# Row 0 of a two-layer graph network: load order, block 0 as float32 products, opening products of zeros

## The chip, the core and the metric

The kernel runs on one core of a Trainium2 chip. Its engines are TensorE (PE in the profile, with its weight loads as PEld), VectorE (DVE), ScalarE (ACT), GpSimd (POOL) and SyncE (SP, which issues DMAs). The metric is the device time of one execution in microseconds; the figure quoted for a kernel is the median of its runs.

## The reference

`x` is 8192x128, `adj` is 8192x8192, both float32. Per row the result is a layer norm of x plus a two-layer graph network:

```python
h = relu(adj @ (x @ W1) + b1)
h = relu(adj @ (h @ W2) + b2)
x = layernorm(x + h, axis=-1)          # eps 1e-5
```

## The kernel before

The host hands over adj transposed and cut into 16x16 blocks of 512x512; each block is two **chunks** of 128 x 2 x 512 (512 KB). `x_t` is x transposed, cut into 16 blocks of 128x512 (256 KB). Call y = x @ W1 and z = h @ W2. All sums are kept transposed: 128 features on the partitions, 512 nodes in the free dimension.

A chunk is normally **split**: ACT rounds it to float32r (`a_hi`, L292), DVE subtracts to get the rest (`a_lo`, L363), and TensorE makes three products per 128 rows (L500: y_lo with a_hi, L502: y_hi with a_hi, L504: y_hi with a_lo), six per chunk. y and z are split in the same way (y: L296 and L367). Where a chunk is **native**, TensorE multiplies it unsplit as float32 (L494); before the change this is so only for the first chunk of each row of the closing stage. A float32 product shows up as two instructions in the profile.

The program is a list of chunks, `plan.chunks`, made by `Plan`. All engines walk that list, each with its own hand-written order of waits. Rows 0 to 15 of the adjacency each run over 16 blocks for layer one; from row 2 on, chunks also feed layer two, and a closing stage does the rest with the layer norm. Row 0 differs from the other rows in that y is made along the way: `sum_y(kb)` (L508 to L513) multiplies x's block kb with W1 in four products into the PSUM bank `small[kb % 2]`, ACT rounds it (`round_y`), DVE makes the rest (`rest_of_y`), and the two chunks of block kb follow. Before the loop TensorE does `sum_y(0)` and `sum_y(1)`, and after block kb's second chunk `sum_y(kb + 2)`.

All loads are issued by SP, in one queue (L262 to L279): w1, x blocks 0 and 1, chunk 0, then w2, b1, b2 and the identity, x block 2, chunk 1, and from there on two chunks to one block of x. Chunks go to one of nine slots (`a_raw`, `RAW = 9`), whose memory `a_lo` shares; chunks 0 to 3 (blocks 0 and 1 of row 0) go instead to `z_place`, where a later phase finds them again. The load of chunk n waits until chunk n - 9 has been used by TensorE (`a_used`, L242). `make_h1(0)`, in row 1, is the first that needs w2 and the biases.

`h1` is a 128x512 buffer that layer one's result passes through (L379); `z_raw` holds the unsplit z for the closing stage's native chunks.

Of the kernel before, what the change touches and what calls it, by code (L numbers as in the profile page):

```python
# [11 lines left out]
P = 128  # L12
D = 128
BLOCK = 512
TILES = BLOCK // P
HALF = 2
CHUNKS = TILES // HALF
RAW = 9
HI = 4
GROUP = 2  # L20
ALIGN = 32
ALONE = 2
EPS = 1e-5

# [36 lines left out]
class Plan:  # L61


    def __init__(self, blocks):
        self.blocks = blocks
        self.chunks, self.row_begins = [], []
        for r in range(blocks):
            phase, j = r // GROUP, r % GROUP
            self.row_begins.append(len(self.chunks))
            for kind, q, kb in row_plan(phase, blocks):  # L70
                of = GROUP * q + j if kind == AGAIN else r
                sums = {LAYER1: [("one", r)], FUSED: [("one", r), ("two", r)],
                        AGAIN: [("again", phase, of)]}[kind]
                for half in range(CHUNKS):
                    place = None
                    if kind == LAYER1 and kb // GROUP == phase and kb % GROUP < columns_kept(phase, blocks):
                        place = ("z", half, kept_column(j, kb % GROUP, blocks))
                    if kind == AGAIN and q == phase - 1 and kb % GROUP < columns_kept(q, blocks):
                        place = ("z again", half, kept_column(j, kb % GROUP, blocks))
                    self.chunks.append(Chunk(kind, of, kb, half, sums, place, False))  # L80
        self.closing = len(self.chunks)
# [37 lines left out]
        self.split, self.loads = [], {}  # L119
        at_slot = [0] * RAW  # L120
        for n, c in enumerate(self.chunks):
            self.split.append(sum(not d.native for d in self.chunks[:n]))
            if c.place is None or c.place[0] == "z":
                at_slot[n % RAW] += 1
                self.loads[n] = at_slot[n % RAW]
        self.split_chunks = [n for n, c in enumerate(self.chunks) if not c.native]
# [9 lines left out]
def gnn_kernel(nc, a_t, x_t, w1, b1, w2, b2, ident, out):  # L136
# [9 lines left out]
    with ExitStack() as ctx:  # L146
# [6 lines left out]
        def sem(name):  # L153
            return ctx.enter_context(nc.semaphore(name))
# [39 lines left out]
        x_in = [sem(f"x_in{g}") for g in rows]  # L194
        a_in = [sem(f"a_in{s}") for s in range(RAW)]
        early_in = [sem(f"early_in{i}") for i in range(blocks // HALF)]
        a_hi_made, a_lo_made, a_used = sem("a_hi_made"), sem("a_lo_made"), sem("a_used")
        y_summed, y_hi_made, y_lo_made = sem("y_summed"), sem("y_hi_made"), sem("y_lo_made")
        h1_made, z_raw_made = sem("h1_made"), sem("z_raw_made")
        z_summed, z_hi_made, z_lo_made = sem("z_summed"), sem("z_hi_made"), sem("z_lo_made")  # L200
# [3 lines left out]
        inverted, shift_made, result_made = sem("inverted"), sem("shift_made"), sem("result_made")  # L204
        stored = sem("stored")

        def slot(n):
# [14 lines left out]
        def lo(n):  # L222
            return a_lo[:, n % RAW, :, :]

        def row_ends(w):
            return plan.at[w, GROUP * CHUNKS - 1] + 1
# [8 lines left out]
        def _(sp):  # L235
            def load_x(kb):
                sp.dma_start(side[:, kb, :], x_t[:, kb * BLOCK:(kb + 1) * BLOCK]).then_inc(x_in[kb], 16)

            def load(n):
                c = chunks[n]  # L240
                if n >= RAW:
                    sp.wait_ge(a_used, n - RAW + 1)  # L242
                if c.place is not None and plan.reread_before(n) is not None:
                    sp.wait_ge(a_lo_made, split[plan.reread_before(n)] + 1)
                sp.dma_start(raw(n), a_t[c.row * in_dram + CHUNKS * c.kb + c.half, :, :, :])\
                    .then_inc(a_in[n % RAW], 16)

# [13 lines left out]

            sp.dma_start(w1_sb[:, :], w1).then_inc(w1_in, 16)  # L262
            load_x(0)
            load_x(1)
            early = sorted(rows, key=lambda column: plan.last_of_column[column])
            for n, c in enumerate(chunks):
                while early and n > plan.last_of_column[early[0]] + RAW:
                    load_early(early.pop(0))
                if c.kind == CLOSE and n + 1 == row_ends(c.row) and c.row >= 5:
                    store(c.row - 5)  # L270
                if c.place is None or c.place[0] == "z":
                    load(n)
                if n == 0:
                    sp.dma_start(w2_sb[:, :], w2).then_inc(weights_in, 16)
                    sp.dma_start(bias[:, 0:1], b1).then_inc(weights_in, 16)
                    sp.dma_start(bias[:, 1:2], b2).then_inc(weights_in, 16)
                    sp.dma_start(id_sb[:, :], ident).then_inc(weights_in, 16)
                if n < plan.row_begins[1] and c.half == 0 and c.kb + 2 < blocks:
                    load_x(c.kb + 2)  # L279
            for w in range(blocks - 5, blocks):  # L280
# [4 lines left out]
        def _(act):  # L285
            def round_chunk(n):
                c = chunks[n]
                if n in plan.loads:
                    act.wait_ge(a_in[n % RAW], 16 * plan.loads[n])
                if split[n] >= HI:  # L290
                    act.wait_ge(a_used, plan.split_chunks[split[n] - HI] + 1)
                nc.scalar.copy(hi(n), raw(n)).then_inc(a_hi_made, 1)  # L292

            def round_y(kb):
                act.wait_ge(y_summed, kb + 1)
                nc.scalar.copy(y_hi[:, kb, :], small[:, kb % 2, :]).then_inc(y_hi_made, 1)  # L296

# [21 lines left out]
            def normalise(w):  # L319
# [5 lines left out]
                last.then_inc(result_made, 1)  # L325

            nc.scalar.preload_act_table(ACT.Sqrt)
            for r in rows:
                begin = plan.row_begins[r]
                for n in range(begin, plan.row_begins[r + 1]):  # L330
                    at = n - begin
                    if r > 0 and at == 6:
                        round_z(r - 1)
                    if r == 0 and at < 2:
                        round_y(at)
                    if r == 0 and at >= 5 and at % 2 == 1:
                        round_y(at // 2)
                    round_chunk(n)

# [20 lines left out]
        def _(dve):  # L360
# [4 lines left out]
            def rest_of_y(kb):  # L365
                dve.wait_ge(y_hi_made, kb + 1)
                nc.vector.tensor_tensor(y_lo[:, kb, :], small[:, kb % 2, :], y_hi[:, kb, :],  # L367
                                        ALU.subtract).then_inc(y_lo_made, 1)
# [38 lines left out]
            def invert(w):  # L407
# [10 lines left out]
                if w >= 2:  # L418
# [6 lines left out]
                    .then_inc(shift_made, 1)  # L425

            nc.vector.memset(eps[:, :], EPS).then_inc(eps_set, 1)
            for r in rows:
                begin = plan.row_begins[r]
                for n in range(begin, plan.row_begins[r + 1]):  # L430
# [9 lines left out]
                    for s in plan.leaving:  # L440
                        if plan.last[s] + HI == n:
                            take_out(s)
                    rest_of_chunk(n)

# [23 lines left out]
        def _(pe):  # L468
# [9 lines left out]
            def sum_chunk(n):  # L478
                c = chunks[n]
                if c.native:  # L480
                    if c.place is not None:
                        pe.wait_ge(early_in[c.row // HALF], 16)
                    else:
                        pe.wait_ge(a_in[n % RAW], 16 * plan.loads[n])
                else:
                    pe.wait_ge(a_lo_made, split[n] + 1)
                for t in range(HALF):
                    k = slice((HALF * c.half + t) * P, (HALF * c.half + t + 1) * P)
                    for s in c.sums:
# [3 lines left out]
                        if c.native:  # L493
                            last = nc.tensor.matmul(total(s), z_raw[:, t * P:(t + 1) * P],  # L494
                                                    y_place[:, c.place[2] + t, :] if c.place else
                                                    a_raw[:, n % RAW, t, :],
                                                    start=begins, stop=ends, skip_group_check=goes_on)
                            continue
# [9 lines left out]
            def sum_y(kb):  # L508
                pe.wait_ge(x_in[kb], 16)
                for t in range(TILES):  # L510
                    last = nc.tensor.matmul(small[:, kb % 2, t * D:(t + 1) * D], side[:, kb, t * P:(t + 1) * P],  # L511
                                            w1_sb[:, :], start=True, stop=True)
                last.then_inc(y_summed, 1)  # L513

# [9 lines left out]
            def turn(w):  # L524
# [5 lines left out]
                last.then_inc(turned, 1)  # L530

            pe.wait_ge(w1_in, 16)
            sum_y(0)
            sum_y(1)
            for r in rows:
                begin = plan.row_begins[r]
                for n in range(begin, plan.row_begins[r + 1]):
                    c = chunks[n]
                    if r == 0 and c.half == 0:
                        pe.wait_ge(y_lo_made, c.kb + 1)  # L540
# [6 lines left out]
                    if r > 0 and n - begin == 1:  # L547
                        sum_z(r - 1)
                    if r == 0 and c.half == CHUNKS - 1 and c.kb + 2 < blocks:
                        sum_y(c.kb + 2)  # L550
# [42 lines left out]
```

## Time and profile before

| | us |
|---|---|
| median of 3 runs | 1455.22 |
| lowest, highest run | 1455.18, 1455.41 |
| the profiled execution | 1457.38 |
| span of the profile in it | 1455.6 |
| TensorE busy in the span | 1440.2 |
| DVE busy | 1052.7 |
| ACT busy | 872.3 |

The page of the profile lists each engine's busy time and the costliest groups of instructions. The timeline gives instructions in order of time; a bracket at the end of a row tells how long the engine was idle before it and what released it. The chain of waits goes back from the last instruction to what released each step, so its rows are start and share of the path; a product's own duration in the timeline includes its way through the array, while the chain gives the pace. SPq is SP's queue, on which DMAs are issued; a DMA's time to landing counts from its issue.

### The profile page before, as it was taken

To read this page: it belongs to the slowest core of one execution; us is meant where nothing else is said; L and a number is where in the kernel's file an instruction comes from. 1 tells how busy PE (TensorE), PEld (TensorE's weight loads), DVE (VectorE), ACT (ScalarE), POOL (GpSimd) and SP (SyncE) were. 2 spreads that over 40 slices of the span, in tenths; PEclk is the share of its full clock that TensorE was granted. 3 is DMA by queue.
4 is the path that set the end of the run, shared out by engine and by line. 5 is a ranking of instruction groups with operands and counts; after the bars stand their busy time and mean duration, and the time that the engine had idled before them with its cause. 6 is when DMAs were issued, how large, how long until landed. Compare 5 with 4: busy or idle time off the path is not lost.

```text
span 1455.6 us, 16741 instructions
## 1 busy us (share of the span) xinstructions
PE 1440.2 (99%) x6432; PEld 1185.2 (81%) x6432; DVE 1052.7 (72%) x1031; ACT 872.3 (60%) x914; POOL 0.2 (0%) x4
## 2 busy tenths in 40 slices
PE   7999999999999999999999999999999999999998
PEld 6888888888888888888888888888888888888775
DVE  6898888777777776767666667667667667666887
ACT  5777766666555556555555555555545545545786
POOL 0000000000000000000000000000000000000000
PEclk9999999999999999999999999999999999999999
DMA  9998797878786877868878878868878788989996
GB/s 353 338 379 293 288 358 260 306 260 322 241 291 248 298 277 246 288 228 285 280 249 277 269 249 278 266 234 276 264 238 269 247 262 277 316 314 327 327 335 217
DMA packets 117151, 412.36 MB, mean 283 GB/s; under 512 B 13264, under 2 KB 13648, under 8 KB 117072
## 3 DMA queue, kind: packets, MB, share of 16 engines
q1 hardware_dynamic: 117072, 411.29, 81.8%
q8 instruction: 51, 0.84, 0.2%
q14 instruction: 28, 0.23, 0.1%
HBM read 407.05 MB, written 4.19 MB: 283 GB/s over the span
## 4 chain that ended last, share of the span: by engine, by line
PE 98%; DMA 0%; DVE 0%; SPq 0%; ACT 0%; issue 0%; ACTq 0%
PE one L500 16%; PE one L502 16%; PE one L504 16%; PE again L500 8%; PE again L504 8%; PE again L502 8%; PE two L500 7%; PE two L504 7%; PE two L502 7%; PE again L494 2%; PE small L520 1%; PE small L511 1%; PE one L529 0%; DMA z_place<-a_t 0%; DVE a_lo L363 0%; DVE side L397 0%
## 5 line engine op out<-in xcount | busy, mean ns | idle before, releaser
L363 DVE TENSOR_TENSOR a_lo<-a_raw,a_hi 128x1024 fp32r<-128x1024 f32 x704 | 855.9, 1223 | 332.1 <-ACT a_hi L292 294.8
L292 ACT CAST a_hi<-a_raw 128x1024 fp32r<-128x1024 f32 x704 | 736.7, 1050 | 485.8 <-PE two L504 347.8
L500 PE MATMUL one<-a_hi,y_lo 128*128 128x512 f32 x1024 | 401.6, 392 | 4.0 <-DVE a_lo L363 4.0
L504 PE MATMUL one<-a_lo,y_hi 128*128 128x512 f32 x1024 | 399.2, 390 | 0.0
L502 PE MATMUL one<-a_hi,y_hi 128*128 128x512 f32 x1024 | 399.2, 390 | 0.0
L500 PEld LDWEIGHTS one<-a_hi,y_lo 128*128 128x128 f32 x1024 | 192.6, 188 | 43.8 <-DVE a_lo L363 2.8
L504 PEld LDWEIGHTS one<-a_lo,y_hi 128*128 128x128 f32 x1024 | 192.6, 188 | 40.2
L502 PEld LDWEIGHTS one<-a_hi,y_hi 128*128 128x128 f32 x1024 | 192.6, 188 | 38.9
L500 PE MATMUL again<-a_hi,z_lo 128*128 128x512 f32 x544 | 219.3, 403 | 0.1
L504 PE MATMUL again<-a_lo,z_hi 128*128 128x512 f32 x544 | 212.0, 390 | 0.0
L502 PE MATMUL again<-a_hi,z_hi 128*128 128x512 f32 x544 | 211.8, 389 | 0.0
L502 PE MATMUL two<-a_hi,z_hi 128*128 128x512 f32 x448 | 174.3, 389 | 0.0
L504 PE MATMUL two<-a_lo,z_hi 128*128 128x512 f32 x448 | 174.3, 389 | 0.0
L500 PE MATMUL two<-a_hi,z_lo 128*128 128x512 f32 x448 | 174.3, 389 | 0.0
L500 PEld LDWEIGHTS again<-a_hi,z_lo 128*128 128x128 f32 x544 | 102.2, 188 | 24.1 <-issue 3.6
L502 PEld LDWEIGHTS again<-a_hi,z_hi 128*128 128x128 f32 x544 | 102.2, 188 | 23.9 <-issue 3.6
L363 DVE TENSOR_TENSOR a_lo<-z_place,a_hi 128x1024 fp32r<-128x1024 f32 x80 | 97.4, 1223 | 32.2 <-ACT a_hi L292 27.5
L504 PEld LDWEIGHTS again<-a_lo,z_hi 128*128 128x128 f32 x544 | 102.1, 188 | 21.5
L292 ACT CAST a_hi<-z_place 128x1024 fp32r<-128x1024 f32 x80 | 84.3, 1053 | 48.8 <-PE two L504 26.4
L502 PEld LDWEIGHTS two<-a_hi,z_hi 128*128 128x128 f32 x448 | 84.1, 188 | 17.5
L504 PEld LDWEIGHTS two<-a_lo,z_hi 128*128 128x128 f32 x448 | 84.1, 188 | 17.5
L500 PEld LDWEIGHTS two<-a_hi,z_lo 128*128 128x128 f32 x448 | 84.0, 188 | 17.4
(35 smaller groups left out, 308.5 us busy)
## 6 DMA issues: line engine op xcount, KB each, us to landing
a_raw<-a_t SPq DMA_DIRECT2D x712, 512.0 KB, 5.0
z_place<-a_t SPq DMA_DIRECT2D x40, 512.0 KB, 5.3
side<-x_t SPq DMA_DIRECT2D x16, 256.0 KB, 7.5
x_again<-x_t SPq DMA_DIRECT2D x16, 256.0 KB, 5.2
y_place<-a_t SPq DMA_DIRECT2D x8, 512.0 KB, 6.1
out<-side SPq DMA_DIRECT2D x16, 256.0 KB, 6.0
w_sb<-w SPq DMA_DIRECT2D x2, 64.0 KB, 2.9
id_sb<-ident SPq DMA_DIRECT2D x1, 64.0 KB, 4.5
```

The lines of the kernel that those rows point to most:

```text
L292: nc.scalar.copy(hi(n), raw(n)).then_inc(a_hi_made, 1)
L363: nc.vector.tensor_tensor(lo(n), raw(n), hi(n), ALU.subtract).then_inc(a_lo_made, 1)
L494: last = nc.tensor.matmul(total(s), z_raw[:, t * P:(t + 1) * P], y_place[:, c.place[2] + t, :] if c.place else a_raw[:, n % RAW, t, :], st ...
L500: nc.tensor.matmul(total(s), lo_of[:, c.kb, k], a_hi[:, split[n] % HI, t, :], start=begins, stop=False, skip_group_check=goes_on)
L502: nc.tensor.matmul(total(s), hi_of[:, c.kb, k], a_hi[:, split[n] % HI, t, :], start=False, stop=False, skip_group_check=goes_on)
L504: last = nc.tensor.matmul(total(s), hi_of[:, c.kb, k], a_lo[:, n % RAW, t, :], start=False, stop=ends, skip_group_check=goes_on)
L511: last = nc.tensor.matmul(small[:, kb % 2, t * D:(t + 1) * D], side[:, kb, t * P:(t + 1) * P], w1_sb[:, :], start=True, stop=True)
L520: last = nc.tensor.matmul(small[:, 0, t * D:(t + 1) * D], h1[:, t * P:(t + 1) * P], w2_sb[:, :], start=True, stop=True)
```

## The change

Five things change, all in the opening of row 0.

- **Loads.** w1 is issued on ACT's queue, ahead of its table load. SP issues x block 0, chunks 0 and 1, x block 1, chunks 2 and 3, x block 2, chunk 4, x block 3 and so on: x block kb follows chunk 2*kb - 2. w2, the biases and the identity follow chunk 28's load. Chunks in `z_place` have semaphores of their own (`kept_in`). A load doesn't wait for chunk n - 9 where that one was native and had no slot.
- **Block 0 as float32.** Chunks 0 and 1 are native: no rounding, no rest; TensorE multiplies them with y's block 0 as float32, which ACT copies into `h1`.
- **y's block 0 in two halves.** Its first two products go to `again[0]`, the last two to `small[0]`; ACT copies each half as soon as it is made. Chunk 0 waits for the first half, chunk 1 for the second. `round_y(0)` and `rest_of_y(0)` stay, since later rows need the split form, and read `h1`.
- **Order on TensorE.** `sum_y(1)` comes after chunk 0, `sum_y(2)` after chunk 2, `sum_y(3)` after chunk 3; from there on the order is the old one.
- **Opening products.** DVE zeroes 128 columns of `z_raw`, and TensorE multiplies them with themselves five times (`FILLERS`) into `two` before it waits for w1.

The diff, cut to its core (the handing over of `landed(n)`, `source_of_y` and `bank_of_y` at places where they only rename is left out):

```diff
+FILLERS = 5
...
-                    self.chunks.append(Chunk(kind, of, kb, half, sums, place, False))
+                    self.chunks.append(Chunk(kind, of, kb, half, sums, place, r == 0 and kb == 0))
...
+        kept_in = {place: sem(f"kept_in{place[1]}_{place[2]}") for place in plan.kept_places}
...
+        def landed(n):
+            return kept_in[chunks[n].place] if chunks[n].place else a_in[n % RAW]
+        def bank_of_y(kb, t):
+            return again[:, 0, :] if kb == 0 and t < HALF else small[:, kb % 2, :]
+        def source_of_y(kb):
+            return h1[:, :] if kb == 0 else small[:, kb % 2, :]
...
# SP
-                if n >= RAW:
+                if n >= RAW and not chunks[n - RAW].native:
+                    sp.wait_ge(a_used, n - RAW + 1)
+                elif n >= RAW and n - RAW in plan.loads and chunks[n - RAW].place is None:
                     sp.wait_ge(a_used, n - RAW + 1)
...
-            sp.dma_start(w1_sb[:, :], w1).then_inc(w1_in, 16)
+            x_follows = {1: 1, 3: 2}
+            x_follows.update({2 * kb - 2: kb for kb in range(3, blocks)})
             load_x(0)
-            load_x(1)
...
-                if n == 0:
+                if n == CHUNKS * blocks - 4:
                     sp.dma_start(w2_sb[:, :], w2).then_inc(weights_in, 16)
...
-                if n < plan.row_begins[1] and c.half == 0 and c.kb + 2 < blocks:
-                    load_x(c.kb + 2)
+                if n in x_follows:
+                    load_x(x_follows[n])
...
# ACT
+            def copy_y(half):
+                act.wait_ge(y_half_summed if half == 0 else y_summed, 1)
+                k = slice(half * HALF * P, (half + 1) * HALF * P)
+                nc.scalar.copy(h1[:, k], bank_of_y(0, half * HALF)[:, k]).then_inc(y_raw_made, 1)
...
+            act.dma_start(w1_sb[:, :], w1).then_inc(w1_in, 16)
             nc.scalar.preload_act_table(ACT.Sqrt)
+            for half in range(CHUNKS):
+                copy_y(half)
...
-                    round_chunk(n)
+                    if not chunks[n].native:
+                        round_chunk(n)
...
# DVE
+            nc.vector.memset(z_raw[:, :P], 0.0).then_inc(zeros_set, 1)
...
-                    rest_of_chunk(n)
+                    if not chunks[n].native:
+                        rest_of_chunk(n)
...
# TensorE
                 if c.native:
-                    if c.place is not None:
+                    if c.kind == LAYER1:
+                        pe.wait_ge(y_raw_made, c.half + 1)
+                    if n not in plan.loads:
                         pe.wait_ge(early_in[c.row // HALF], 16)
                     else:
-                        pe.wait_ge(a_in[n % RAW], 16 * plan.loads[n])
+                        pe.wait_ge(landed(n), 16 * plan.loads[n])
...
+                            weights = h1 if c.kind == LAYER1 else z_raw
+                            last = nc.tensor.matmul(total(s), weights[:, k], raw(n)[:, t, :],
...
+                    if kb == 0 and t == HALF - 1:
+                        last.then_inc(y_half_summed, 1)
...
+            pe.wait_ge(zeros_set, 1)
+            for _ in range(FILLERS):
+                nc.tensor.matmul(two[:, :P], z_raw[:, :P], z_raw[:, :P], start=True, stop=True)
             pe.wait_ge(w1_in, 16)
             sum_y(0)
-            sum_y(1)
...
-                    if r == 0 and c.half == 0:
+                    if r == 0 and c.half == 0 and not c.native:
                         pe.wait_ge(y_lo_made, c.kb + 1)
...
+                    if n == 0:
+                        sum_y(1)
+                    if n == 2:
+                        sum_y(2)
-                    if r == 0 and c.half == CHUNKS - 1 and c.kb + 2 < blocks:
+                    if r == 0 and n >= 3 and c.half == CHUNKS - 1 and c.kb + 2 < blocks:
                         sum_y(c.kb + 2)
```

## Rows read from the trace of the kernel before

**Rows 1.** The page, part 1: busy us, share of the span, instructions

```profile
PE 1440.2 (99%) x6432; PEld 1185.2 (81%) x6432; DVE 1052.7 (72%) x1031; ACT 872.3 (60%) x914; POOL 0.2 (0%) x4
```

**Rows 2.** Waits of PE, whole span: total us, times, longest us

```profile
PE small L511 <- DMA side<-x_t: 4.2, 1, 4.2
PE one L500 <- DVE a_lo L363: 4.0, 2, 2.0
PE one L529 <- DVE side L397: 0.8, 1, 0.8
```

**Rows 3.** Timeline of SP's queue, 0 to 22 us: start, duration, instruction

```profile
0.73 0.39 SPq L262 DMA_DIRECT2D w_sb<-w  x1
1.17 0.90 SPq L237 DMA_DIRECT2D side<-x_t  x2
...
2.58 0.43 SPq L274 DMA_DIRECT2D w_sb<-w  x1
...
11.66 5.29 SPq L245 DMA_DIRECT2D a_raw<-a_t  x2
```

**Rows 4.** Timeline of the engines, 4 to 14 us: start, duration, instruction

```profile
4.19 3.51 PE L511 MATMUL small<-w_sb,side 128*128 128x128 f32 x16 [4.19 <-DMA side<-x_t]
...
6.27 0.58 ACT L296 CAST y_hi<-small 128x512 fp32r<-128x512 f32 x1 [4.26 <-PE small L511]
...
6.89 0.69 DVE L367 TENSOR_TENSOR y_lo<-small,y_hi 128x512 fp32r<-128x512 f32 x1 [6.03 <-ACT y_hi L296]
...
7.20 1.04 ACT L292 CAST a_hi<-z_place 128x1024 fp32r<-128x1024 f32 x1 [0.34 <-DMA z_place<-a_t]
...
8.27 1.22 DVE L363 TENSOR_TENSOR a_lo<-z_place,a_hi 128x1024 fp32r<-128x1024 f32 x1 [0.70 <-ACT a_hi L292]
...
9.64 0.47 PE L500 MATMUL one<-a_hi,y_lo 128*128 128x512 f32 x1 [1.95 <-DVE a_lo L363]
...
11.31 1.04 ACT L292 CAST a_hi<-z_place 128x1024 fp32r<-128x1024 f32 x1 [2.58 <-DMA z_place<-a_t]
...
13.67 0.79 PE L500 MATMUL one<-a_hi,y_lo 128*128 128x512 f32 x1 [2.04 <-DVE a_lo L363]
```

**Rows 5.** The chain that ended last, 16 to 22 us: start, duration, step

```profile
16.17 0.43 PE one L504
16.59 1.41 PE small L511 x8
18.00 0.23 PE one L500
...
20.73 0.89 PE small L511 x8
21.62 0.23 PE one L500
```

**Rows 6.** The same chain in the closing stage: one native chunk, four instructions

```profile
1441.51 1.72 PE again L494 x4
```

**Rows 7.** Windows: length, busy us by engine, granted clock, DMA share, GB/s

```profile
4.00:8.00 4.00, 3.51 (x16) 3.35 (x16) 0.69 (x1) 1.39 (x2) 0.00 (x0) 1.00 0.74 214
8.00:12.00 4.00, 1.98 (x6) 1.12 (x6) 1.82 (x2) 1.42 (x3) 0.00 (x0) 0.84 0.98 380
12.00:16.00 4.00, 2.33 (x6) 1.85 (x7) 2.82 (x3) 2.61 (x4) 0.00 (x0) 0.50 1.03 415
...
80.00:100.00 20.00, 20.00 (x90) 16.57 (x89) 17.98 (x16) 15.57 (x15) 0.00 (x0) 1.00 1.00 388
...
10.70:17.50 6.80, 4.76 (x15) 3.46 (x14) 4.27 (x4) 4.18 (x4) 0.00 (x0) 0.50 1.03 412
```

**Rows 8.** DMA issues, one by one: w1, x block 0, chunk 0; KB, us to landing

```profile
w_sb<-w SPq DMA_DIRECT2D x1, 64.0 KB, 2.0
side<-x_t SPq DMA_DIRECT2D x1, 256.0 KB, 2.9
z_place<-a_t SPq DMA_DIRECT2D x1, 512.0 KB, 5.1
```

More of the change, by code:

```diff
@@ L119, in __init__ @@
         self.split, self.loads = [], {}
-        at_slot = [0] * RAW
+        self.kept_places = sorted({c.place for c in self.chunks if c.place and c.place[0] == "z"})
+        loaded = {}
         for n, c in enumerate(self.chunks):
@@ L123, in __init__ @@
             if c.place is None or c.place[0] == "z":
-                at_slot[n % RAW] += 1
-                self.loads[n] = at_slot[n % RAW]
+                into = c.place or n % RAW
+                loaded[into] = loaded.get(into, 0) + 1
+                self.loads[n] = loaded[into]
         self.split_chunks = [n for n, c in enumerate(self.chunks) if not c.native]
@@ L198, in gnn_kernel @@
         y_summed, y_hi_made, y_lo_made = sem("y_summed"), sem("y_hi_made"), sem("y_lo_made")
-        h1_made, z_raw_made = sem("h1_made"), sem("z_raw_made")
+        h1_made, z_raw_made, y_raw_made = sem("h1_made"), sem("z_raw_made"), sem("y_raw_made")
+        zeros_set, y_half_summed = sem("zeros_set"), sem("y_half_summed")
         z_summed, z_hi_made, z_lo_made = sem("z_summed"), sem("z_hi_made"), sem("z_lo_made")
@@ L245, in load @@
                 sp.dma_start(raw(n), a_t[c.row * in_dram + CHUNKS * c.kb + c.half, :, :, :])\
-                    .then_inc(a_in[n % RAW], 16)
+                    .then_inc(landed(n), 16)
             def load_early(column):
@@ L288, in round_chunk @@
                 if n in plan.loads:
-                    act.wait_ge(a_in[n % RAW], 16 * plan.loads[n])
+                    act.wait_ge(landed(n), 16 * plan.loads[n])
                 if split[n] >= HI:
@@ L292, in round_chunk @@
                 nc.scalar.copy(hi(n), raw(n)).then_inc(a_hi_made, 1)
+            def copy_y(half):
+                act.wait_ge(y_half_summed if half == 0 else y_summed, 1)
+                k = slice(half * HALF * P, (half + 1) * HALF * P)
+                nc.scalar.copy(h1[:, k], bank_of_y(0, half * HALF)[:, k]).then_inc(y_raw_made, 1)
             def round_y(kb):
                 act.wait_ge(y_summed, kb + 1)
-                nc.scalar.copy(y_hi[:, kb, :], small[:, kb % 2, :]).then_inc(y_hi_made, 1)
+                if kb == 0:
+                    act.wait_ge(y_raw_made, CHUNKS)
+                nc.scalar.copy(y_hi[:, kb, :], source_of_y(kb)).then_inc(y_hi_made, 1)
             def round_z(r):
@@ L366, in rest_of_y @@
                 dve.wait_ge(y_hi_made, kb + 1)
-                nc.vector.tensor_tensor(y_lo[:, kb, :], small[:, kb % 2, :], y_hi[:, kb, :],
+                nc.vector.tensor_tensor(y_lo[:, kb, :], source_of_y(kb), y_hi[:, kb, :],
                                         ALU.subtract).then_inc(y_lo_made, 1)
@@ L493, in sum_chunk @@
                         if c.native:
-                            last = nc.tensor.matmul(total(s), z_raw[:, t * P:(t + 1) * P],
-                                                    y_place[:, c.place[2] + t, :] if c.place else
-                                                    a_raw[:, n % RAW, t, :],
+                            weights = h1 if c.kind == LAYER1 else z_raw
+                            last = nc.tensor.matmul(total(s), weights[:, k], raw(n)[:, t, :],
                                                     start=begins, stop=ends, skip_group_check=goes_on)
@@ L510, in sum_y @@
                 for t in range(TILES):
-                    last = nc.tensor.matmul(small[:, kb % 2, t * D:(t + 1) * D], side[:, kb, t * P:(t + 1) * P],
+                    last = nc.tensor.matmul(bank_of_y(kb, t)[:, t * D:(t + 1) * D], side[:, kb, t * P:(t + 1) * P],
                                             w1_sb[:, :], start=True, stop=True)
+                    if kb == 0 and t == HALF - 1:
+                        last.then_inc(y_half_summed, 1)
                 last.then_inc(y_summed, 1)
```

## The prediction

> **What bounds the kernel now.** I read the page's shares first: TensorE is busy 99% of the span [rows 1], so nothing but its idle or slow time can be won. The waits of TensorE come next [rows 2]: in the whole execution it waits 4.2 us for the first block of x, 4.0 us (two waits of 2.0) for DVE's rest of a chunk, and 0.8 us near the end. Both of the first two lie in the opening, so I read that stretch in the timeline [rows 3, 4], the chain [rows 5] and the windows [rows 7]. The opening loses time in three ways:
>
> 1. Waiting for data. TensorE's first product starts at 4.19. After y's first two blocks it stands until 9.64, since chunk 0 lands only at 7.20 and then passes one cast (1.04 us) and one subtraction (1.22 us). Chunk 1 is cast at 11.31 after 2.58 us without data, so TensorE stands again until 13.67 [rows 4].
> 2. Loads in another order than the need. SP spends from 2.58 to about 4.4 on w2, the two biases and the identity, ahead of chunk 1 [rows 3]. In 4 to 8 us only 214 GB/s are moved; from 12 us on it is 415 [rows 7].
> 3. A low clock. The first 16 products take 3.51 us, 0.22 us each [rows 4]; later, eight of the same kind take 0.89 us, 0.11 each [rows 5]. The opening thus runs at half pace, though the clock column reads 1.00 there: I take the pace. After the two gaps the granted clock is 0.50 from 10.7 to 17.5 us [rows 7], the 1.2 GHz level, and a split product takes 0.43 us in place of 0.23 [rows 5].
>
> From 18.00 on the chain is TensorE alone: a block of row 0 (two split chunks and one block of y) takes 21.62 - 18.00 = 3.62 us. The measuring point is the start of chunk 4, at 21.62 now: from there on neither the products nor their order change. Up to it TensorE has 4 y blocks x 0.89 plus 4 chunks x 1.37 (six at 0.228), 9.0 us of work at full pace; 12.6 us are lost.
>
> **The change, part by part.**
>
> Loads. x block 0 is issued at 0.73, where w1 stood, in place of 1.17 [rows 3]; 2.9 us from issue to landing [rows 8] gives 3.63. w1 goes out on ACT's queue at about 0.72, lands in 2.0 us [rows 8], some 2.8, and is covered by x. Ends for x: 3.63, and 4.07 (no gain, should w1 get in its way); I take 3.65. Chunk 0 is issued next, at about 1.17. The 512 KB behind x take 1.3 us at 415 GB/s [rows 7], landing at 4.9; with its old 5.1 us from issue [rows 8] it would be 6.3. In between, as the queue is no longer fed small loads but landings trail more when it is full: 5.6. Then chunk 1 (1.3 us) at 6.9 and x block 1 (256 KB, 0.65 us) at 7.55, chunks 2 and 3 at 8.85 and 10.15, x block 2 at 10.8, chunk 4 at 12.1.
>
> The four small loads go behind chunk 28's load: they take 4 x 0.43 = 1.7 us of SP there. What is queued behind them is the load of chunk 29, and SP runs up to nine chunks ahead, 9 x 1.8 = 16 us, which hides it; without that cover it would cost 1.7 us. Their users wait in row 1, over 10 us later. The loads of chunks 9 and 10 lose their wait for chunks 0 and 1 (SP stood for most of 5.29 us at 11.66 [rows 3]); nothing was late from that, so I count nothing.
>
> Opening products of zeros. Five float32 products of 128 columns are ten instructions; at the pace of the first ones, 10 x 0.22 = 2.2 us. They wait for a memset of 128x128 on DVE (a 128x512 subtraction takes 0.69 us [rows 4], a quarter is 0.17; ends 0 and 0.69), so they run from about 1.1 to 3.3, before x lands; with 0.69 until 3.8, which the wait for chunk 0 hides. They can do one thing: raise the clock sooner. y's block 0 then ends at 3.65 + 0.89 = 4.5, else at 3.65 + 1.76 = 5.4.
>
> Block 0 as float32. Removed: two casts of 1.04 and two subtractions of 1.22 from the path. Added: two ACT copies of half a y block (a full cast is 0.58 [rows 4]: 0.29 to 0.58 each, I take 0.4). A new wait stands before chunk 0's products: the copy of the first half. It is made four instructions into y's block 0, so at 5.1 (low clock) or 4.5 (high), before the 5.6 of chunk 0's data; the second half is needed only by chunk 1. Block 0's own split of y (0.58 and 0.69) stays, for later rows; ACT and DVE do it while TensorE is in chunk 0. Nobody waits.
>
> A float32 chunk is four instructions, 1.72 us in the closing stage [rows 6], in place of 1.37: 0.35 more each, 0.7 in all, on the path unless it fills a gap. Chunk 0 runs from 5.6 to 7.3 at the high clock. Ends: 9.0 at the low one throughout; if the clock comes up half way, as it must have done at the latest between 7.7 and 9.6 before (the products from 9.64 on follow at 0.23), 8.2.
>
> Moved: y's block 1 comes after chunk 0, waiting for x block 1, and chunk 1 is queued behind that wait though its data is there. It runs from 7.6 to 8.5. From here the path is the old one, once: cast of y, cast of chunk 2, its subtraction, first product. From 6.27 to 9.64 that took 3.37 us with 0.34 of waiting for data [rows 4], so 3.03: chunk 2 starts at 8.54 + 3.03 = 11.57. Chunk 1 in float32 (8.5 to 10.2) fits inside, so its extra 0.35 costs nothing, and TensorE stands for 1.35 us. That gap is what is late next: this part of the stall isn't removed.
>
> Then chunk 2, y's block 2, chunk 3 (3.62 in all) and y's block 3 (0.89): chunk 4 starts at 16.1. Its data (12.1) needs about 2.4 us of cast and subtraction, 14.5, so loads don't hold it; a block's 1.31 MB take 3.2 us at 415 GB/s (3.4 at 388) against 3.62 of products, so the lead grows. The gain is 21.6 - 16.1 = 5.5 us with the clock high in chunk 0, 4.9 with it rising half way. I take 5.3.
>
> The DMA rate carries this: 415 GB/s in 12 to 16 us and 388 in 80 to 100 us, in row 1 [rows 7]. The Trainium skill, page DMA: Bandwidth & Descriptors, Specifications, gives a limit of about 358 GB/s from HBM per core; by that, x block 1 would land 0.4 us later and each block be paced by its loads at 3.66 us, for an estimated gain of 4.9. The trace doesn't agree (415 and 388), and the measurement decides.
>
> The profiled execution took 1457.38 us, 1.8 more than its span of 1455.6; the median of the runs is 1455.22, 2.2 below it. The opening should be the same in both, so I take 5.3 off each: 1452.1 for a profiled execution, 1449.9 for the median.
>
> **The rivals.**
>
> The clock falls again in the gap before chunk 2. It fell at 10.7 after TensorE had stood for 1.94 us (7.70 to 9.64) and then worked about one. The new opening has idle stretches of 1.1 us (before chunk 0) and 1.35 (before chunk 2) between work of 1.7 to 2.6 us: less idle, but not none. Price: a block at 0.43 in place of 0.23 per product takes 3.6 us more, half a block 1.8. Gain 1.7 to 3.5; time 1451.7 to 1453.5, middle 1452.3. Against it: no gap is as long as the one before the fall. The Trainium skill, page TensorE: Matmul & The Clock Gate, Part 1: The HAM clock gate, says that the point of the change varies from run to run, as it hangs on when the first matmul comes. By that, either outcome could turn up in any execution; the three runs of before lie within 0.23 us, which speaks for one fixed course.
>
> The products of zeros don't help at all and the clock stays low until about 17.5, as it did before. y block 0 until 5.4, chunk 0 until 9.0, y block 1 until 10.8, chunk 1 until 14.3, chunk 2 and the rest at half pace: chunk 4 at about 20.4, gain 1.2, time 1454.0. Against it: the first 16 products alone were followed by the high clock at 9.64, and here work starts earlier and is denser.
>
> The change doesn't do what it says: the new order isn't faster, because the queue, not the order, set the landings. If the loads kept the 214 GB/s of 4 to 8 us [rows 7], 256 KB would take 1.22 us, chunk 4 (the twelve such pieces behind x block 0) would land near 18.3 and start at 20.7, and a block would take 6.1 us of loading against 3.62. Each block then loses 2.5: after the first the kernel is behind the old one by 1.6 us, after the second by 4.1, near 1459.3. What decides is whether the rate is above 362 GB/s (1.31 MB in 3.62 us) by then. Against it: 415 GB/s as soon as SP issues only large loads.
>
> x and chunk 0 land as early as a full rate allows (x block 1 at 6.9): the gain grows to 6.2, time 1449.0.
>
> **How the numbers follow.** Forecast, 1449.2 to 1450.5, with 1449.9: 0.65. Clock falls again: 0.17. Clock low throughout: 0.06. Loads set the pace: 0.03. Faster landings: 0.05. Something not seen, either way: 0.04. The bound of 0.2% is 2.9 us, about what a measurement here can tell from no change, so 1452.3: the forecast, the fast landings and half of the falling clock lie below it, with a share of the unseen, 0.81; the rest of the falling clock and the low clock are within it, 0.15; slower 0.04. The range for 8 in 10 reaches from the fast landings into the middle of the falling clock: 1449.0 to 1452.4.
>
> **What would show it.** Right: casts of ACT start with y's copies, none for chunks 0 and 1; TensorE's instruction count is 6432 + 10 - 4 = 6438; the first L511 products near 3.65; the first float32 chunk near 5.6; one gap of about 1.3 us before chunk 2 near 11.6; chunk 4 near 16.1; no granted clock of 0.50 after 8 us; over 390 GB/s from 4 us on. Wrong: a gap before chunk 0 beyond 6.3, a granted clock of 0.50 in 8 to 18 us, or TensorE waits for loads after chunk 4.

## The result and the profile after

| | before | after |
|---|---|---|
| median of 14 runs each, us | 1455.55 | 1453.95 |
| lowest, highest | 1454.76, 1457.50 | 1453.12, 1454.86 |
| the profiled execution | 1457.38 | 1453.96 |
| its span | 1455.6 | 1452.2 |

By the medians the changed kernel is faster by 1.6 us, where 5.3 were forecast, and 1453.95 lies outside the range of 1449.0 to 1452.4. The ratio of the runs is 0.9985 (95% interval 0.9978 to 0.9992; of the medians alone 0.9989), so the gain is small, but larger than the noise. The two profiles differ by 3.4 us, the two medians by 1.6; where that comes from is the first thing the experiments had to tell.

The page of the kernel after, part 1, answers to [rows 1]:

```profile
PE 1441.9 (99%) x6438; PEld 1185.3 (82%) x6438; DVE 1050.4 (72%) x1030; ACT 870.7 (60%) x914; POOL 0.2 (0%) x4
```

The count is the 6438 that was worked out. The waits of its TensorE, whole span, answer to [rows 2]:

```profile
PE one L533 <- DVE a_lo L393: 1.3, 1, 1.3
PE two L570 <- DVE z_raw L457: 1.0, 1, 1.0
...
PE again L544 <- DMA w_sb<-w: 0.7, 1, 0.7
```

The 8.2 us of waiting in the opening have become 3.0 (1.3 + 1.0 + 0.7), and the longest single wait is the gap before chunk 2. So far the change did what it was meant to do. The timeline of its engines in the opening (start, duration, instruction; L570 the products of zeros, L544 y, L529 the float32 chunks, L533 the first split product) answers to [rows 4]:

```profile
1.04 2.50 PE L570 MATMUL two<-z_raw 128*128 128x128 f32 x10 [1.04 <-DVE z_raw L457]
...
4.22 1.22 PE L544 MATMUL again<-w_sb,side 128*128 128x128 f32 x4 [0.67 <-DMA w_sb<-w]
...
5.23 1.06 PE L544 MATMUL small<-w_sb,side 128*128 128x128 f32 x4
...
6.09 3.41 PE L529 MATMUL one<-z_place,h 128*128 128x512 f32 x4
...
9.33 1.05 PE L544 MATMUL small<-w_sb,side 128*128 128x128 f32 x8
...
10.22 1.88 PE L529 MATMUL one<-z_place,h 128*128 128x512 f32 x4
...
13.36 0.47 PE L533 MATMUL one<-a_hi,y_lo 128*128 128x512 f32 x1 [1.25 <-DVE a_lo L393]
```

Chunk 0 takes 3.41 us and chunk 1, the same four instructions, 1.88: the clock rose only near the end of chunk 0. y starts at 4.22, not 3.65. The chain (start, duration, step) answers to [rows 5]; it begins with the landing of w1 and not with that of x:

```profile
0.72 3.45 DMA w_sb<-w
4.22 1.22 PE again L544 x4
5.44 0.85 PE small L544 x4
6.29 3.20 PE one L529 x4
9.50 0.91 PE small L544 x8
10.43 0.59 ACT y_hi L322
...
13.36 0.47 PE one L533
...
17.24 0.89 PE small L544 x8
18.13 0.23 PE one L533
```

Chunk 4 starts at 18.13, where 16.3 was forecast (21.6 less 5.3). The DMA issues one by one (w1, x block 0, chunks 0 and 1, x block 1; KB, us to landing) answer to [rows 8]:

```profile
w_sb<-w ACTq DMA_DIRECT2D x1, 64.0 KB, 3.4
side<-x_t SPq DMA_DIRECT2D x1, 256.0 KB, 3.3
z_place<-a_t SPq DMA_DIRECT2D x1, 512.0 KB, 4.1
z_place<-a_t SPq DMA_DIRECT2D x1, 512.0 KB, 6.0
side<-x_t SPq DMA_DIRECT2D x1, 256.0 KB, 6.2
```

With their issues at 0.72, 0.73, 1.17, 1.65 and 2.11 they land at 4.17, 4.0, 5.3, 7.65 and 8.3. The windows (length, busy us by engine, granted clock, DMA share, GB/s) answer to [rows 7]:

```profile
4.00:8.00 4.00, 3.78 (x11) 2.75 (x12) 0.56 (x1) 1.36 (x3) 0.00 (x0) 1.00 1.01 392
8.00:12.00 4.00, 4.00 (x15) 1.93 (x13) 0.84 (x3) 1.57 (x3) 0.00 (x0) 1.00 1.03 411
12.00:16.00 4.00, 2.75 (x17) 2.38 (x17) 3.48 (x3) 2.01 (x3) 0.00 (x0) 1.00 1.03 409
```

The DMA rate from 4 us on is close to the 415 GB/s that the prediction worked with (392 to 411, where 4 to 8 us had 214 before). No granted clock of 0.50 stands there, and the chain has every split product after the first of chunk 2 at 0.23 us: the clock did not fall again. The column reads 1.00 even while chunk 0 runs at half pace; it has to be read together with the durations.

### The profile page after: what moved, and what is told of

Read it like the earlier page. It is cut to its first block, busy times and chain, and to the rows that moved or that the text cites. A ratio compares the mean times of both kernels' runs of the same rounds, so it can differ in the third digit from the quotient of the medians.

```text
span 1452.2 us, 16752 instructions
## 1 busy us (share of the span) xinstructions
PE 1441.9 (99%) x6438; PEld 1185.3 (82%) x6438; DVE 1050.4 (72%) x1030; ACT 870.7 (60%) x914; POOL 0.2 (0%) x4
## 4 chain that ended last, share of the span: by engine, by line
PE 99%; DVE 0%; DMA 0%; ACT 0%; issue 0%; ACTq 0%
PE one L533 16%; PE one L535 16%; PE one L537 16%; PE again L537 8%; PE again L533 8%; PE again L535 8%; PE two L537 7%; PE two L535 7%; PE two L533 7%; PE again L529 2%; PE small L555 1%; PE small L544 1%; PE one L564 0%; DMA w_sb<-w 0%; PE one L529 0%; DVE a_lo L393 0%
## 5 line engine op out<-in xcount | busy, mean ns | idle before, releaser
L533 PE MATMUL one<-a_hi,y_lo 128*128 128x512 f32 x1020 | 399.4, 392 | 1.3 <-DVE a_lo L393 1.3
L533 PEld LDWEIGHTS one<-a_hi,y_lo 128*128 128x128 f32 x1020 | 191.6, 188 | 40.7 <-issue 2.1
L533 PE MATMUL again<-a_hi,z_lo 128*128 128x512 f32 x544 | 219.3, 403 | 0.1
L533 PE MATMUL two<-a_hi,z_lo 128*128 128x512 f32 x448 | 174.3, 389 | 0.0
L533 PEld LDWEIGHTS again<-a_hi,z_lo 128*128 128x128 f32 x544 | 102.2, 188 | 24.2 <-issue 3.6
L535 PEld LDWEIGHTS two<-a_hi,z_hi 128*128 128x128 f32 x448 | 84.1, 188 | 17.5
L533 PEld LDWEIGHTS two<-a_hi,z_lo 128*128 128x128 f32 x448 | 84.1, 188 | 17.5
```

The lines of the kernel that those rows point to most:

```text
L533: nc.tensor.matmul(total(s), lo_of[:, c.kb, k], a_hi[:, split[n] % HI, t, :], start=begins, stop=False, skip_group_check=goes_on)
L535: nc.tensor.matmul(total(s), hi_of[:, c.kb, k], a_hi[:, split[n] % HI, t, :], start=False, stop=False, skip_group_check=goes_on)
```

## The experiments

The theory is that two things took the difference: the reference (the traced execution of the kernel before was a longer one than its median) and the clock, which stayed low through chunk 0. The rivals are late landings, and parts of the change that bring nothing.

**The kernel before, three more profiles** (no edit).

> The kernel before, unchanged, profiled in another execution. Theory A (the opening's clock differs from execution to execution): the low stretch of the granted clock lies elsewhere or is shorter than the 6.8 us (10.7 to 17.5) of the first profile, chunk 4 starts between 18.5 and 21.6 instead of at 21.62, and the span is shorter by the same amount. Theory B (the opening is the same in every execution; the first profiled execution was longer for another reason): chunk 4 starts within 0.3 us of 21.62 and any difference in the span arises after it.

> The kernel before, unchanged, once more. Its timed runs lie in two groups, near 1455.3 and near 1457.5, and both profiles so far (1457.38 and 1457.11) are of the upper one. Theory A (the groups are two courses of the clock in the opening): an execution near 1455.3 has chunk 4 at 19 to 19.6 us instead of 21.0 to 21.6, with the high clock from chunk 1 or 2 on; one near 1457.3 has it at 21.0 to 21.6 with a low stretch that ends after 17. Theory B (the groups differ elsewhere): chunk 4 starts at 21 to 21.6 in either.

> The same again, to meet the other group. Theory A: time less the start of chunk 4 is 1436.0 within 0.3 us (1457.38 - 21.62 = 1435.8, 1457.11 - 20.95 = 1436.2), whichever group it falls in. Theory B: that difference varies by 2 us with the group.

Their times are 1457.11, 1455.57 and 1457.13; with the trace that the prediction read they are the first to fourth profile of this kernel. Chunk 4 in the chain of the second profile (1457.11):

```profile
20.95 0.23 PE one L500
```

The chain of the third (1455.57):

```profile
13.61 0.51 PE one L500
...
15.27 0.89 PE small L511 x8
...
18.90 0.89 PE small L511 x8
19.79 0.23 PE one L500
```

and of the fourth (1457.13):

```profile
13.43 0.80 PE one L500
15.07 0.43 PE one L500
16.35 1.34 PE small L511 x8
...
20.43 0.89 PE small L511 x8
21.32 0.23 PE one L500
```

These two hardly differ up to the start of chunk 1 at 13.4 to 13.6; both run chunk 0 at the low clock. Then the third profile runs chunk 1 at 0.23 us per product and the fourth at 0.43. In the first, which the prediction read [rows 4, 5, 7], the clock had risen early, for chunk 0, and fell after it; in the second it fell too, but later (granted clock 0.50 from 15 to 17 us). All four, and the changed kernel, agree within 0.4 us on one figure, the time less the start of chunk 4:

| execution | time | chunk 4 | difference |
|---|---|---|---|
| before, first profile | 1457.38 | 21.62 | 1435.8 |
| before, second profile | 1457.11 | 20.95 | 1436.2 |
| before, third profile | 1455.57 | 19.79 | 1435.8 |
| before, fourth profile | 1457.13 | 21.32 | 1435.8 |
| after | 1453.96 | 18.13 | 1435.8 |

The nine other profiles that follow give 1435.8 to 1436.2 as well. So the difference between executions and between kernels lies ahead of chunk 4, to within 0.4 us, as theory A had it. Over 87 runs of the kernel before, 46 lie below 1456.2 (median 1455.3) and 41 above (1457.3). The three runs that the prediction knew, 1455.18 to 1455.41, were all of the lower kind, and its trace was of the upper. Of these four profiles only the third is of the lower kind; that its course of the clock (high from chunk 1 on) is the course of that kind rests on it and on one more execution below (1455.28, five products of zeros).

**No opening products**: `FILLERS = 0`.

> The changed kernel without the five opening products of zeros. Theory A (the five products end too early, at 3.5, and TensorE stands until 4.2, so the high clock comes only from the work after 4.2): same time as the changed kernel within 0.5 us, first high-clock products again at about 9 us. Theory B (the products bring the rise forward): the clock rises later, chunk 4 starts 1 us or more after 18.1, and the time is 1 to 2 us above the changed kernel's 1453.95.

1453.61 us median (ratio to before 0.9981, 0.9972 to 0.9989). Its chain has chunk 0 at the low clock for most of its length, as in the changed kernel, and chunk 2 at 13.27:

```profile
6.35 3.06 PE one L529 x4
```

Theory A: the five products changed nothing, and the two kernels' runs overlap (1453.13 to 1454.15 without them, 1453.12 to 1454.86 with them). In the changed kernel the products end at 3.5, and TensorE stands until 4.22.

**Seven in place of five**: `FILLERS = 7`.

> The changed kernel with seven opening products in place of five, so that TensorE has work from 1.0 without a gap until w1 and x land at about 4.2 (7 x 0.44 = 3.1 us). Theory A (what keeps the clock low through chunk 0 is the gap of 0.7 us before y): the clock rises between 4.5 and 8 instead of at 9.2, chunk 0 takes less than its 3.2 us, chunk 2 starts between 12.2 (then set by x block 1's landing at 8.3) and 13.3, and the time falls by 0.5 to 1.2 us. Theory B (products of zeros do nothing for the clock): no difference within 0.3 us.

1453.06 us (0.9978, 0.9970 to 0.9987), 0.9 below the changed kernel and 0.55 below the kernel without the products. Its timeline:

```profile
6.12 1.98 PE L529 MATMUL one<-z_place,h 128*128 128x512 f32 x4
...
8.18 1.16 PE L544 MATMUL small<-w_sb,side 128*128 128x128 f32 x8
...
9.38 0.58 ACT L322 CAST y_hi<-small 128x512 fp32r<-128x512 f32 x1 [1.93 <-PE small L544]
...
12.31 0.47 PE L533 MATMUL one<-a_hi,y_lo 128*128 128x512 f32 x1 [1.25 <-DVE a_lo L393]
```

Chunk 0 takes 1.98 us in place of 3.41, as in the forecast's first case. The chain now starts with another landing, that of x block 1, and chunk 4 is at 17.10:

```profile
2.10 6.04 DMA side<-x_t
8.18 1.17 PE small L544 x8
...
16.21 0.89 PE small L544 x8
17.10 0.23 PE one L533
```

The high clock came ahead of chunk 0, and the time fell as theory A had it: there was work from 1.05 on, and y's weight loads (PEld) stood for 0.15 us before they began, where they stand for 0.96 in the changed kernel. One profile alone could be chance, as the course differs between executions (with x block 1 first, below, the clock was high early although y's weight loads stood for 0.71 us); the medians speak for the effect. Seven products also are more work than five, and no run has that work with the gap, so whether the gap or the amount of work decides is not shown. Between the two profiles chunk 4 moves by 1.0 us (18.13 to 17.10) and the time by 0.65 (1453.96 to 1453.31). So the low clock cost 0.6 to 1.0 us.

**w1 back at the head of SP's queue**:

```diff
-            act.dma_start(w1_sb[:, :], w1).then_inc(w1_in, 16)
...
+            sp.dma_start(w1_sb[:, :], w1).then_inc(w1_in, 16)
             load_x(0)
```

> The changed kernel with w1 at the head of SP's queue again instead of on ACT's. Theory A (two queues at once made both land late: w1 at 4.17 where alone it took 2.0 us, x at 4.0): w1 lands near 2.7 and x near 4.0, so y starts within 0.2 us of its 4.22 and the time is the same within 0.3 us. Theory B (issue time on SP is what counts): everything behind w1 is 0.45 us later and the time rises by 0.4 us.

1453.85 us (0.9984, 0.9975 to 0.9993): the same, theory A. y starts at 4.11. Issuing w1 on ACT's queue gained SP 0.44 us, but nothing landed sooner for it: w1 took 3.45 us from its issue in place of 2.0 [rows 8], and x landed at 4.0 in both kernels. That agrees with the Trainium skill, page Trainium Kernel Development and Optimization, Key Constraints: the queues of SP and ACT run on the same 16 DMA engines, and a second one saves issue time only.

**The products of zeros alone**, five of them put into the kernel before.

> The kernel before with the five opening products of zeros alone. Theory A (the clock's course decides between the two groups of times, but in the old order chunk 0 lands at 7.2 and TensorE stands for 2 us before it in any case): y's blocks are made no sooner than by 0.9 us, chunk 0 still starts at 9.6 to 10.3, and the time stays within the old range, median within 0.8 us of the kernel before. Theory B (the products of zeros are what gains): 1 us or more faster.

1455.68 us (1.0002, 0.9993 to 1.0011): nothing is gained, and its runs lie in the same two groups (six at 1455.0 to 1455.7, five at 1457.0 to 1457.7). Chunk 0 starts at 9.70 in its profile, set by its landing, its cast and its rest.

**Block 0 split again**, the rest of the change kept:

```diff
-                    ... sums, place, r == 0 and kb == 0))
+                    ... sums, place, False))
...
-            return h1[:, :] if kb == 0 else small[:, kb % 2, :]
+            return small[:, kb % 2, :]
...
-            for half in range(CHUNKS):
-                copy_y(half)
```

> The changed kernel with block 0 split again, y's block 0 made in one bank and no copies of it; the order of loads, the opening products and y block 1 after chunk 0 are kept. Theory A (the order of loads carries the gain; float32 block 0 trades a wait of 2.4 us for rounding against 3.4 us of slow products): chunk 0 starts at 7.8 (landing 5.3, y's split ready by 7.3, cast and rest behind each other on ACT and DVE), takes 2.7 at the low clock, y block 1 from 10.5 or sooner, chunk 2 at about 13.6 to 14.6: time 0 to 1.2 us above the changed kernel's 1453.95. Theory B (float32 block 0 carries the gain): the time is back within 0.5 us of the kernel before.

1460.97 us (1.0033, 1.0021 to 1.0046): slower than the kernel before by 5 us, which neither theory had. Its timeline:

```profile
12.23 1.28 PE L540 MATMUL small<-w_sb,side 128*128 128x128 f32 x8
13.54 0.59 ACT L320 CAST y_hi<-small 128x512 fp32r<-128x512 f32 x1 [5.41 <-PE small L540]
14.02 2.94 ACT L310 CAST a_hi<-z_place 128x1024 fp32r<-128x1024 f32 x3
...
16.38 0.79 PE L529 MATMUL one<-a_hi,y_lo 128*128 128x512 f32 x1 [2.88 <-DVE a_lo L389]
```

ACT's order has the rounding of y block 1 ahead of chunk 1's cast. With y block 1 after chunk 0, chunk 1's cast waits for it: ACT stands for 5.41 us, TensorE for 2.88 before chunk 1, and the clock falls behind that (0.50 from 17 to 19). The expectation had left that queue out. So this run does not tell what the order of loads gains from what float32 gains; the next pair does.

**x block 1 ahead of chunk 0**, in the loads and on TensorE:

```diff
-            x_follows = {1: 1, 3: 2}
+            x_follows = {3: 2}
...
             load_x(0)
+            load_x(1)
...
             sum_y(0)
+            sum_y(1)
...
-                    if n == 0:
-                        sum_y(1)
```

> The changed kernel with x block 1 loaded straight after x block 0, ahead of chunk 0, and y's block 1 made before chunk 0. Theory A (the low clock stretches the chain y block 0, chunk 0, y block 1, split of y 1, cast and rest of chunk 2, in that order, and taking y block 1 out of it frees chunk 2 from the clock): chunk 0 starts about 0.7 us later, at the clock's rise it is under way, and chunk 2 follows chunk 1 with a gap below 0.8 us, at 11.8 to 12.4 in place of 13.36; time 1 us shorter than the changed kernel's. Theory B (the loads' landings set chunk 2): chunk 2 lands at 9.6 as before and starts at 12.0, but chunk 0 and 1 at the low clock end after that, so the gain is under 0.4 us.

1452.76 us (0.9978, 0.9969 to 0.9987). Its timeline:

```profile
6.99 3.67 PE L530 MATMUL one<-z_place,h 128*128 128x512 f32 x8 [0.19 <-DMA z_place<-a_t]
...
9.89 1.04 ACT L311 CAST a_hi<-z_place 128x1024 fp32r<-128x1024 f32 x1 [2.37 <-DMA z_place<-a_t]
...
12.34 0.47 PE L534 MATMUL one<-a_hi,y_lo 128*128 128x512 f32 x1 [1.68 <-DVE a_lo L394]
```

The gain of 1.2 over the changed kernel is theory A's, but the wait is theory B's. The gap before chunk 2 did not shrink (1.68 us): the clock was high already at 6.99, so both chunks of block 0 end at 10.7, and chunk 2 waits for its own data, which land at 9.86.

**The same with block 0 split** (both edits above): the order of loads without float32.

> Large loads first, in the order x 0, x 1, chunks 0, 1, 2, 3, with w1 on ACT's queue and the five opening products, both blocks of y made before chunk 0, and block 0 split as in the kernel before: the order of loads without float32 block 0. Theory A (order and float32 each carry about half): chunk 0 lands at 6.9, cast and rest end at 9.2, chunk 0 starts at 9.3, chunk 1 at 10.7 to 11, chunk 2 at 12.2 to 13; 0 to 1 us slower than x block 1 first with float32 (1452.8), since the two wait for chunk 2's data alike. Theory B (float32 block 0 is needed, since TensorE stands from 6.8 to 9.3 and the clock falls again): 2 to 3.5 us slower than 1452.8, with a granted clock of 0.50 in 10 to 17 us.

1453.23 us (0.9981, 0.9972 to 0.9990), 0.5 above the last. Its first products and the window around them:

```profile
9.02 0.77 PE L530 MATMUL one<-a_hi,y_lo 128*128 128x512 f32 x1 [2.41 <-DVE a_lo L390]
...
8.00:12.00 4.00, 2.98 (x7) 2.43 (x8) 4.00 (x5) 3.15 (x4) 0.00 (x0) 0.58 1.02 408
```

By the time this is theory A: the order of loads, with float32 block 0 left out, takes most of the gain (some 2 us off the lower kind of runs, 1455.3). The fall of the clock that theory B named did come (0.58 on average from 8 to 12 us, with chunk 0 at 0.43 us per product), but not its price of 2 to 3.5 us. Float32 adds 0.5 here; it removes a stand of 2.41 us, but chunk 2's landing then sets the rest.

**x block 1 first and seven products; the same with chunk 2 loaded ahead of chunk 1.** For the second of these, SP's loop also runs over chunks 0, 2, 1, 3 and on.

> x block 1 ahead of chunk 0, and seven opening products. Theory A (with x block 1 first, the landing of chunk 2 at 9.86 sets chunk 2, whatever the clock does before): no faster than five products, 1452.8 within 0.3 us. Theory B (the clock still costs): 0.5 us faster or more.

> As the last, with chunk 2 loaded ahead of chunk 1. Theory A (chunk 2's landing, then cast and rest, set its start): chunk 2 lands near 8.6 and can be ready at 11.1, chunk 1 lands near 9.9 and, unrounded, runs from 9.9 to 11.6, chunk 2 starts at 11.7 in place of 12.34: 0.6 us faster than the last, near 1452.2. Theory B (another wait takes its place): chunk 1 now ends later than 12.3 and nothing is gained.

1452.73 us (0.9980, 0.9971 to 0.9988) and 1452.27 (0.9973, 0.9963 to 0.9983). Both are as theory A had them. Seven products add nothing once x block 1 comes first, though the clock is higher sooner (the first half of y takes 0.71 us in place of 1.22), and chunk 2 ahead of chunk 1 gives another 0.5. The second one's timeline:

```profile
8.57 1.04 ACT L312 CAST a_hi<-z_place 128x1024 fp32r<-128x1024 f32 x1 [0.63 <-DMA z_place<-a_t]
...
9.93 1.95 PE L531 MATMUL one<-z_place,h 128*128 128x512 f32 x4 [0.89 <-DMA z_place<-a_t]
...
11.31 0.79 PE L535 MATMUL one<-a_hi,y_lo 128*128 128x512 f32 x1
```

Chunk 2 is ready before chunk 1 has ended, so no gap is left ahead of it; TensorE stands for 0.89 us ahead of chunk 1 instead. This kernel is the fastest of these, 1.7 us below the changed kernel, and its runs spread over 0.3 us (1452.14 to 1452.46).

## Why the prediction was wrong

**The reference: the step that failed first.** The prediction saw 2.2 us between the profiled time and the median, and took them to lie outside the opening: "The opening should be the same in both". They lie in the opening. The traced execution had chunk 4 at 21.62; one with a time near the median (1455.57) has it at 19.79. So the gain was counted from an execution of 1457.38 and taken off a median of 1455.22, whose runs had not lost those 2.2 us; 1.8 of them show between the two profiles. Against its own trace the change gained 3.4 us, not 1.6. In the four profiles the clock rose ahead of chunk 0 twice and behind it twice. The rival that cited the Trainium skill, page TensorE: Matmul & The Clock Gate, Part 1: The HAM clock gate, had the means to see it: the page says that the point of the change varies from run to run, and the trace now agrees (chunk 4 from 19.79 to 21.62 in four profiles). The prediction set three runs within 0.23 us against it; three were too few.

**The clock in chunk 0: the forecast's own end.** The prediction gave 7.3 for the end of chunk 0 at the high clock, 8.2 with a rise half way and 9.0 at the low one, and took a value between the first two. It ended at 9.50. The products of zeros had been credited with an earlier rise; five bring none and seven bring it, and the difference is a start of chunk 4 at 17.10 for 18.13, 1.0 us. They had been sized to end just ahead of x, and a term of the loads was off: y was to start at 3.65 and started at 4.22. That this gap is why five are not enough is likely by the run with seven, but not shown.

**Landings.** w1 was to land at 2.8 and be covered by x; it came last, at 4.17. x landed at 4.0, near the later of the two ends that the prediction gave for it (4.07, "should w1 get in its way"), not at the 3.65 taken. Chunk 0 came earlier than taken (5.3 for 5.6), x block 1 later (8.3 for 7.55). With the high clock (seven products) this last one sets the chain: chunk 4 at 17.10 for 16.1, of which 0.6 is the landing, 0.15 the way from y block 1 to chunk 2 and 0.3 the products from there on, mostly the first of chunk 2 (0.47 us in place of 0.23).

These make up the difference: 2.2 (reference) + 1.0 (clock) + 0.8 (landings and the rest, against the 16.3 that a gain of 5.3 means) = 4.0 of the 4.05 us between 1449.9 and 1453.95.

**What held.** The waits for data and for rounding ahead of chunks 0 and 1 went, and these came as forecast: the instruction count, the DMA rate of 392 to 411 GB/s, the loads of w2 and the rest at no cost, one gap of 1.3 us before chunk 2 behind the old path of y block 1 (though at 13.36, not 11.57), and everything after chunk 4 the same to within 0.4 us. None of the four rivals came whole: the clock did not fall again, loads did not set the pace, and x block 1 did not land earlier. The second rival was half right: the five products of zeros don't help at all. But the clock did not stay low until 17.5, and chunk 4 started at 18.13, not at 20.4; that its time of 1454.0 is the measured one is chance, as it holds the same 2.2 us of reference. One sum was off as well: the falling clock's 1451.7 to 1453.5 has its middle at 1452.6, not 1452.3.

## What to carry to other kernels

Before a sum is made against one traced execution, ask whether that execution is one of those that the median stands for: a gap between its time and the median that is larger than the scatter of the runs is itself a finding, and a second and third profile of the unchanged kernel cost less than any edit. Where TensorE waits for its first data, as in this opening, its first products may run at either clock (here up to 17.5 us into the span), so price every product of that stretch at both, and look at whether what is to raise the clock runs into the real work without a gap. And in an opening that is fed by one queue, try the loads in the order of the longest path behind each of them and not of who uses them first: x block 1 ahead of chunk 0 gave 1.2 us here, chunk 2 ahead of chunk 1 another 0.5.

## What was not expected of the hardware

The granted clock's column reads 1.00 from the start of the opening, while products run at 0.43 us per 512 columns where 0.23 is the pace at 2.4 GHz: in the third profile of the kernel before it reads 1.00 from 4 to 20 us, though all of chunk 0 is at the low pace, and in the fourth too, though chunks 0 and 1 both are. And a 64 KB load, issued at the same time on a second queue as a 256 KB load on the first, took 3.45 us in place of 2.0 and landed after it.
